# Two-layer graph kernel: ScalarE's split of y moved from behind the cast of the probabilities to between exp and cast, one tile further ahead

## The edit

The high half of `y` was split at the head of ScalarE's step t, for tile t+1 and ahead of the exp of tile t, which puts it in ScalarE's order right behind the cast of tile t-1. Now it is split in step t for tile t+2, behind the exp of tile t and ahead of its cast. The buffer is the one that the scores of tile t have read, and the wait is for those scores. VectorE's and TensorE's programs are the same. Step 0 now splits tile 2; the last two steps split nothing.

```diff
             def layer2_step(t, b, first=False, y=True):
 
-                if y:
-                    act.wait_ge(qk_done, t * NG)
-                    y_hi_tile(t + 1, 1 - b)
                 if not first:
                     act.wait_ge(den_r_done, t)
...
                 nc.scalar.activation(prob[b], score, ACT.Exp, scale=2.0, bias=exp_bias[:, :],
                                      accum_out=den[:, :]).then_inc(exp_done, 1)
+                if y:
+                    act.wait_ge(qk_done, (t + 1) * NG)
+                    y_hi_tile(t + 2, b)
                 act.wait_ge(exp_done, t + 1)
...
-            layer2_step(0, 0, first=True, y=False)
+            layer2_step(0, 0, first=True)
             layer2_step(1, 1)
             with act.Fori(2, NT - 3, 2) as t:
                 for b in range(2):
                     layer2_step(t + b, b)
-            layer2_step(NT - 2, 0)
+            layer2_step(NT - 2, 0, y=False)
             layer2_step(NT - 1, 1, y=False)
```

## The computation

```python
head = (adj > 0); head = head / max(sqrt(sum(head * head, -1)), 1e-12)
inc = adj + head
x = layernorm(x + (inc @ x) / sum(inc, -1))
q, k, v = x @ Wq.T + bq, x @ Wk.T + bk, x @ Wv.T + bv
a = q @ k.T / sqrt(256) + adj + adj
x = layernorm(x + softmax(a) @ v)
```

## The kernel as it stood

| | before |
|---|---|
| time, median of 3 runs | 350.51 us (348.93 to 350.81) |
| the profiled execution: its time | 349.55 us |
| its span | 347.8 us |
| PE busy | 318.7 us (92%) |
| VectorE (DVE) busy | 245.1 us (70%) |
| ScalarE (ACT) busy | 182.1 us (52%) |
| granted TensorE clock, mean | 0.988 |

### One profiled run, no edit

The page is one execution under the profiler, slowest core; times in us unless marked ns, Lnnn a source line. Parts: engine busy times, 40 slices in busy tenths (PEclk is TensorE's granted clock), DMA queues, the critical chain, the costliest instruction groups (busy, mean ns, idle before and its releaser), DMA issues.

```text
span 347.8 us, 7241 instructions
## 1 busy us (share of the span) xinstructions
PE 318.7 (92%) x2524; PEld 244.2 (70%) x2524; DVE 245.1 (70%) x564; ACT 182.1 (52%) x258; POOL 47.3 (14%) x90
## 2 busy tenths in 40 slices
PE   0799998999999999999889999999999999999674
PEld 0689787998989898995455677655666556765563
DVE  3898898888888888755446866568655686557561
ACT  1547898888888888432644224442244423444410
POOL 1012235222222222211000000000000000000010
PEclk9989999999999999999999999999999999999989
DMA  6963336433333333000569978887778876875550
GB/s 204 385 243 122 123 121 201 138 120 129 118 125 121 123 130 129 2 0 2 169 194 222 178 219 198 235 212 163 209 208 220 217 172 196 219 211 121 136 138 30
DMA packets 77136, 55.65 MB, mean 160 GB/s; under 512 B 67776, under 2 KB 72768, under 8 KB 73280
## 3 DMA queue, kind: packets, MB, share of 16 engines
q1 hardware_dynamic: 77120, 55.45, 55.4%
HBM read 36.57 MB, written 2.10 MB: 111 GB/s over the span
## 4 chain that ended last, share of the span: by engine, by line
issue 54%; PE 35%; DVE 3%; DMA 3%; ACT 2%; SPq 1%; POOL 1%; POOLq 0%; DVEq 0%; ACTq 0%
PE ps_o L385 20%; PE ps_s L378 7%; DMA adj_s<-in_adj 3%; PE ps_t L412 3%; PE ps_t L419 2%; DVE inc L697 2%; PE ps_o L460 1%; ACT mask L547 1%; PE ps_t L397 1%; POOL rstd L310 1%; PE ps_o L467 1%; ACT t_hi L553 1%; ACT sign L541 1%; DVE t_lo L707 0%; DVE mask L782 0%
## 5 line engine op out<-in xcount | busy, mean ns | idle before, releaser
L385 PE MATMUL ps_o<-v_split,t_hi 128*128 128x256 f16 x512 | 86.3, 276 | 5.5 <-DMA t_lo<-p_lo 5.5
L385 PE MATMUL ps_o<-x_split,t_hi 128*128 128x256 f16 x480 | 81.7, 273 | 0.2
L385 PE MATMUL ps_o<-v_split,t_lo 128*128 128x256 f16 x256 | 70.6, 276 | 0.0
L385 PE MATMUL ps_o<-x_split,t_lo 128*128 128x256 f16 x240 | 65.4, 273 | 0.0
L385 PEld LDWEIGHTS ps_o<-v_split,t_hi 128*128 128x128 f16 x512 | 50.5, 99 | 15.6 <-issue 4.1
L707 DVE TENSOR_TENSOR t_lo<-ps_s,t_hi 128x512 f16<-128x512 f32 x64 | 43.2, 684 | 16.5 <-ACT t_hi L553 16.5
L495 PE MATMUL ps_s<-xt_hi,yt_hi 128*128 128x512 f16 x128 | 48.6, 380 | 5.5 <-DVE chunk_max L889 5.4
L385 PEld LDWEIGHTS ps_o<-x_split,t_hi 128*128 128x128 f16 x480 | 46.3, 98 | 6.1 <-DVE t_lo L707 0.8
L495 PE MATMUL ps_s<-xt_lo,yt_hi 128*128 128x512 f16 x128 | 48.5, 379 | 0.0
L495 PE MATMUL ps_s<-xt_hi,yt_lo 128*128 128x512 f16 x128 | 48.5, 379 | 0.0
L310 POOL TENSOR_TENSOR rstd<-var_eps,minus_half 128x1 f32<-128x1 f32 x32 | 17.5, 548 | 212.1 <-DVE var_eps L722 212.1
(11 more groups left out here) (90 smaller groups left out, 450.8 us busy)
## 6 DMA issues: line engine op xcount, KB each, us to landing
adj_s<-in_adj SPq DMA_DIRECT2D x30, 1024.0 KB, 5.4
adj_s<-in_adj SPq DMA_DIRECT2D x4, 512.0 KB, 7.1
xs<-in_x SPq DMA_DIRECT2D x4, 512.0 KB, 8.7
out<-out_t SPq DMA_DIRECT2D x16, 128.0 KB, 2.5
wq_s<-in_wq SPq DMA_DIRECT2D x1, 256.0 KB, 5.6
wk_s<-in_wk SPq DMA_DIRECT2D x1, 256.0 KB, 5.7
wv_s<-in_wv_t SPq DMA_DIRECT2D x1, 256.0 KB, 9.0
t_hi<-p_hi SPq DMA_TRANSPOSE x16, 3.8
```

The source lines that it names most:

```text
L385: last = nc.tensor.matmul(ps_o[b][:, 0:D], left[:, j, :], right[:, j, c:c + D], start=(j == 0 and a == 0), stop=(j == NT - 1 and a == 2))
```

## Timing with the edit

The edit saved 3.3% of the run time.

The changed kernel takes 337.78 us (median of 4 runs, 337.65 to 339.27) beside 350.61 us for the kernel before (348.93 to 350.81). The ratio is 0.967 with a 95% interval of 0.9646 to 0.9695, that is 10.7 to 12.4 us saved; the two medians by themselves differ by 12.8 us, a little more than that.

What follows compares the result with a forecast made beforehand. The loop through exp, cast and VectorE was taken to set layer 2's step at 10.89 us, then TensorE at 10.4. Savings of 6.3, about 1.2 and some 4 us, together 11.5, take 350.5 to 339 us, range 335.5 to 344.

Steps and rivals of the forecast that it cites:

- The loop falls to about 9.6 us: Layer 2 loop through exp, cast and VectorE: low probabilities start about 1.25 us earlier, so 10.89 us falls to about 9.6.
- TensorE becomes the limit at 10.4 us: Layer 2: with the exp loop below TensorE's 10.4 us of work per tile, TensorE sets the step.
- 13 steps times 0.48 us is 6.3 us: Layer 2 steps: TensorE no longer loses about 0.48 us per step to late bank releases by VectorE, 6.3 us saved.
- The first tile's release comes 1.2 us earlier: Start of layer 2: the same shift brings the first tile's release about 1.2 us earlier.
- Some 4 us at the end: Last two tiles: of 5.5 us or more waiting for turned low probabilities, first wait and part of second go, some 4 us.
- Slower, 356 us, if the delay of the cast were paid in each step: Layer 2: if the cast sets the low probabilities' start, 0.40 us paid in 14 steps, 5.6 us; chance of slower 0.03.

## Afterwards

### Why the prediction was nearly right

The prediction was 339 us with a range of 335.5 to 344; 337.78 us was measured. The main cause of the 12 us is the one it named. In the kernel before, VectorE's low part of `y`, its row sum and the first score chunk stood in line behind the split of `y`, which came out behind ScalarE's cast. So in each step 1.7 us, the split and that work, lay between the end of the cast and the low probabilities (245.43 and 247.09 us in one step), and from the exp of tile 4 on the loop through exp, cast and VectorE took 10.9 to 11.0 us per tile where TensorE has 10.4 us of work. With the split ahead of the cast that work runs under the cast. Two runs show it from both sides: with ScalarE's old order, but VectorE's low part of `y` moved behind the low probabilities, the kernel took 340.06 us; with ScalarE's new order, but VectorE held until the cast had ended, it took 349.33 us.

One step of the kernel before shows the line on VectorE (timeline; start us, duration us, instruction, idle before):

```profile
245.89 0.42 DVE L925 TENSOR_TENSOR yt_lo<-y_t,yt_hi 128x256 f16<-128x256 f16 x1 [3.03 <-ACT yt_hi L651]
246.24 0.15 DVE L907 RECIPROCAL den_r<-den 128x1 f32 x1
246.47 0.69 DVE L889 CUSTOM_DVE_ANT_0 adj_s<-ps_s,adj_s 128x512 f32<-128x512 f32 x1
...
247.09 2.29 DVE L933 TENSOR_TENSOR p_lo<-inc,p_hi 128x2048 f16<-128x2048 f32 x1
```

VectorE did the low part of `y` at 245.89 us, after an idle time of 3.03 us, and the first chunk behind it at 246.47 us, though TensorE had gone on from that tile's chunks to the next product at 243.03 us and the exp had read `score` by 243.5 us. The Trainium skill, on the page Perfetto Trace Analysis, section Tensor Engine Instruction (MATMUL, LD_WEIGHTS), says that ACT, DVE and GPSIMD are strict FIFO (first in, first out). The trace agrees: the chunk, ready some 3 us before, stayed behind the low part of `y`.

- *The loop falls to about 9.6 us.* It fell by as much as forecast. The forecast took 1.25 us off the 10.9 us of one step; the first five steps of the changed kernel, where the loop runs at its own pace, take 9.0 to 9.6 us, each 1.2 to 1.5 us less than the same step before. Some are below 9.6 us because the first four steps were shorter in the kernel before, too (10.2 to 10.6 us). The split was put at its 0.40 us; the cast starts 0.30 us after it, since the two overlap by 0.1 us.
- *TensorE becomes the limit at 10.4 us.* Right. Its products start 10.42 us apart in the changed kernel, but for the first step (10.62), it has no wait from 174 to 323 us, and a further 0.30 us put ahead of the cast in 14 steps left the time at 338.06 us.
- *13 steps times 0.48 us is 6.3 us.* This step failed: TensorE gained 4.8 us between its first product and that of tile 13 (319.70 - 179.26 is 140.44 us before, 312.82 - 177.17 is 135.65 us after). The loss was read from one step in the middle and put on all of them. In the kernel before, TensorE's products were 10.81 us apart in the first step, then still 10.42 us up to tile 4, and only in the last nine steps did they average 10.93 us, 4.6 us in all. Up to there the other loop was no slower than TensorE: the exps of tiles 0 to 4 came 10.24, 10.16, 10.59 and 10.50 us apart, 10.37 on average, and only then 11.0 and 10.9 in turn. The step grows where VectorE's program passes from steps written out one by one to a loop (step 5); no run tests whether that is why.
- *The first tile's release comes 1.2 us earlier.* The first product came 1.22 us earlier, counted from the first scores of the layer (20.27 us before, 19.05 us after).
- *Some 4 us at the end.* Too small: 5.1 us. From the start of tile 13's product to the end of the span it is 28.10 us before and 22.98 us after. The forecast was that the first of the last two waits goes and a part of the second. Of the 5.5 us of waits that it put there, 0.2 us lie at the layer's second product. The first went, but the second hardly changed. The rows are two of the kernel before and one of the changed kernel, in this order:

```profile
328.31 0.38 PE L385 MATMUL ps_o<-v_split,t_hi 128*128 128x256 f16 x2 [3.21 <-DMA t_lo<-p_lo]
...
337.48 0.38 PE L385 MATMUL ps_o<-v_split,t_hi 128*128 128x256 f16 x2 [2.11 <-DMA t_lo<-p_lo]
```

```profile
325.50 0.38 PE L385 MATMUL ps_o<-v_split,t_hi 128*128 128x256 f16 x2 [2.03 <-DMA t_lo<-p_lo]
```

Most of the rest, 1.7 us, lies in the product between the two waits: in the kernel before the starts of its matmuls spread over 6.8 us, with a granted clock of 0.50 (the 1.2 GHz level) between 330 and 332 us, in the changed kernel over 5.1 us at 1.00. That slow stretch is not what made the end late: the last product waits for its turned low probabilities all the same, and starts 10.2 us after the last exp in both kernels (337.48 - 327.28, 325.50 - 315.27).
- *Slower, 356 us, if the delay of the cast were paid in each step.* The delay is paid in the loop's own pace, but it does not reach the time: even with 0.30 us more ahead of the cast the loop took at most 9.9 us at its own pace, below TensorE's 10.42.

Counted on TensorE, the saving is 1.2, 4.8 and 5.1 us, together 11.1; the forecast had 1.2, 6.3 and 4, together 11.5. One term was too large by 1.5 us and another too small by 1.1, and that they nearly cancel was not foreseen: the total is closer than its parts by luck. Counted by the exps it is the same 11.1 us, as the end comes 20.5 us after the exp of the last tile in both kernels. What counts is then what each exp comes earlier: 7.45 us in the first six steps, over 1.2 us a step, 4.27 us in the next eight at TensorE's pace, and 0.58 us given back in the last step.

The change is described as a split one tile further ahead. In ScalarE's stream it is the same sequence of splits as before, each moved ahead of one cast; the tile number only names the step in which the line now stands.

### What to carry to other kernels

On engines that work in order, look at what a small instruction holds up, not at how long it takes. Here VectorE met the result of a 0.4 us split ahead of its other work, and so 1.2 us of that work (245.89 to 247.09 us in one step) stood back until a 1.9 us cast had ended, in each of 14 steps. And when two loops limit each other, read the loss per step at several places: here the first four steps lost 0.1 us each on average, a step in the middle 0.5 us, and as much was saved at the end, where the last tile's chain hangs free, as in the steps.

### What the runs showed of the hardware

- Waits of TensorE of 2 to 4 us were sometimes followed by a stretch at the 1.2 GHz level, and the length did not tell which. With the low part of `y` moved behind the low probabilities, a wait of 2.3 us at the start of the layer was followed at once by 3.3 us with matmuls 0.42 us apart. A wait of 3.2 us near the end of the kernel before was followed by a stretch with a granted clock of 0.50; one of 3.2 us at the same place, with VectorE held until the cast had ended, by none (1.00). A wait of 2.0 us ahead of the last product of the changed kernel was followed by none (1.00); one of 2.0 us at the same place, with a second copy ahead of the cast, by a clock of 0.50 between 328 and 330 us. That profiled execution took 339.81 us where the median was 338.06 us, and its end came 22.1 us after the last exp, not 20.5.
- Two ScalarE instructions behind each other overlap by 0.1 us here: the split of 0.39 us is followed by the cast 0.30 us after its start.
